# Chunk sums of two blocks in one product, and longer idle products in the routing

## What was changed

The chunk weights of two blocks are stacked in the 128 rows of one weight tile. ScalarE copies u of the odd block into rows 0 to 63 of `hu`, beside u of the even block in rows 64 to 127, and one product of 128 rows then adds both blocks to the chunk sum; it is issued two blocks later. The chunk weights are formed in the third and the seventh block (i is 2 and 6 in the loop) instead of ahead of the first sums. The zero fill of the old weight tile goes. In the routing the idle products become fp32r with 512 columns instead of f32 with 128, their counts change, and they stand in front of more of the waits.

```diff
--- before.py
+++ after.py
@@ -148,7 +148,7 @@
         pow_t = sb("pow_t", [S, 4, S])
         carry_w = sb("carry_w", [S, 10, S])
         carry_t = sb("carry_t", [S, 5, S])
-        chunk_w = sb("chunk_w", [P, L, S])
+        chunk_w = sb("chunk_w", [P, L // 2, S])
         stats = sb("stats", [P, L, NB, 6])
         mv1 = sb("mv1", [P, L, NB, 2])
         std = sb("std", [P, L, NB])
@@ -352,8 +353,6 @@
             pool.iota(token[:], pattern=[[1, L], [T, NB]], base=-NTOK, channel_multiplier=L,
                       allow_small_or_imprecise_dtypes=True).then_inc(s_const, 1)
 
-            pool.memset(chunk_w[0:S, :, :], 0.0).then_inc(s_const, 1)
-
 
             pool.wait_ge(s_wa, 3 * 16)
             pool.tensor_scalar(w_mix_h[:], w_mix_s[:], 1.0, 0.0, ALU.mult, ALU.add).then_inc(s_split, 1)
@@ -535,21 +534,22 @@
 
             def chunk_half(n):
 
-                copies(5 + n, [(chunk_w[S:2 * S, n * 8:(n + 1) * 8, :].rearrange("p k s -> p (k s)"),
-                                bank67[S:2 * S, n, :])])
+                both = bank67[S:2 * S, n, :].rearrange("p (k two s) -> p k two s", two=2, s=S)
+                copies(5 + 6 * n, [(chunk_w[(1 - m) * S:(2 - m) * S, n * 4:(n + 1) * 4, :], both[:, :, m, :])
+                               for m in range(2)])
 
             def carry_powers(n):
 
                 r = n // 2
                 if n % 2 == 0:
-                    copies(7 + n, [(carry_w[:, 3 * r + 1, :], bank[2][0:S, 0:S]),
+                    copies(6 + n, [(carry_w[:, 3 * r + 1, :], bank[2][0:S, 0:S]),
                                    (carry_t[:, 2 * r, :], bank[2][0:S, 2 * S:3 * S])])
                 else:
                     pairs = [(carry_w[:, 3 * r + 2:3 * r + 4, :].rearrange("p k s -> p (k s)"),
                               bank[2][0:S, 0:2 * S])]
                     if r < 2:
                         pairs.append((carry_t[:, 2 * r + 1, :], bank[2][0:S, 2 * S:3 * S]))
-                    copies(7 + n, pairs)
+                    copies(6 + n + n // 5, pairs)
 
             def high1(i, par, free):
                 act.wait_ge(s_xt, i + 1)
@@ -563,7 +563,11 @@
                 if free:
                     act.wait_ge(s_e, i - 1)
                     act.wait_ge(s_hu, i - 1)
-                act.activation(mix[:, par, :], bank[2][:, 0:BC], ACT.Identity, bias=bias_s[:, 0:1]).then_inc(s_us, 1)
+                last = act.activation(mix[:, par, :], bank[2][:, 0:BC], ACT.Identity, bias=bias_s[:, 0:1])
+                if par:
+                    last = act.activation(hu[0:S, bass.ds(i - 1, 1), :].rearrange("p o c -> p (o c)"),
+                                          bank[2][S:2 * S, 0:BC], ACT.Identity, bias=bias_s[S:2 * S, 0:1])
+                last.then_inc(s_us, 1)
 
             def sigmoid_a(i, par):
                 act.wait_ge(s_g, i + 1)
@@ -595,14 +599,16 @@
             gate_a(1, 1, False)
             high1(2, 0, True)
             sigmoid_a(1, 1)
-            chunk_half(0)
-            chunk_half(1)
             router_a(0)
             router_a(1)
             std1(2)
             for i in range(2, 8):
                 block_a(i, i % 2, True)
+                if i == 2:
+                    chunk_half(0)
                 carry_powers(i - 2)
+                if i == 6:
+                    chunk_half(1)
                 if i == 5:
                     std1(3)
             act.wait_ge(s_yc, 1)
@@ -773,7 +779,7 @@
                 tr = pow_t[:, 3, :] if r == 0 else carry_t[:, 2 * r - 1, :]
                 t2 = carry_t[:, 2 * r, :]
                 if n:
-                    pe.wait_ge(s_pcp, 6 + n)
+                    pe.wait_ge(s_pcp, 5 + n)
                 if n % 2 == 0:
                     one(bank[2][0:S, 0:S], tr, carry_w[:, 3 * r, :])
                     last = one(bank[2][0:S, 2 * S:3 * S], carry_w[:, 3 * r, :], tr)
@@ -805,7 +811,7 @@
                 if nth:
                     pe.wait_ge(s_us, i)
                 if 3 <= nth <= 8:
-                    pe.wait_ge(s_pcp, 4 + nth)
+                    pe.wait_ge(s_pcp, 3 + nth + nth // 8)
                 for k in range(KC):
                     last = three_pass(bank[2][:, 0:BC], (w_mix_h[:, k, :], w_mix_l[:, k, :]), xs(k), k == 0, k == KC - 1)
                 last.then_inc(s_u, 1)
@@ -821,10 +827,17 @@
 
                 wait_apart(pe, (s_us, i + 1), *([(s_rx, i)] if i else []))
                 for b in range(NB):
-                    pe.transpose(bank[5][:, b * NE:(b + 1) * NE],
-                                 mix[0:NE, par, b * NJ:(b + 1) * NJ], ident[0:NE, 0:NE])
-                pe.matmul(bank67[0:S, 0, 0:BC], chunk_w[:, i, :], mix[:, par, :],
-                          start=(i == 0), stop=(i == L - 1)).then_inc(s_e, 1)
+                    last = pe.transpose(bank[5][:, b * NE:(b + 1) * NE],
+                                        mix[0:NE, par, b * NJ:(b + 1) * NJ], ident[0:NE, 0:NE])
+                last.then_inc(s_e, 1)
+
+            def chunk_pair(m):
+
+                pe.wait_ge(s_us, 2 * m + 2)
+                pe.wait_ge(s_hu, 2 * m + 1)
+                pe.wait_ge(s_pcp, 5 if m < L // 4 else 11)
+                pe.matmul(bank67[0:S, 0, 0:BC], chunk_w[:, m, :], hu[:, 2 * m, :],
+                          start=(m == 0), stop=(m == L // 2 - 1)).then_inc(s_c, 1)
 
             turn_a(0, 0, False)
             turn_a(1, 1, False)
@@ -834,10 +847,7 @@
             turn_a(2, 0, True)
             products_a(1, 1, 1)
             pe.wait_ge(s_pcp, 4)
-            chunk_half(0)
-            chunk_half(1)
-            pe.wait_ge(s_pcp, 6)
-            pe.wait_ge(s_const, 10)
+            pe.wait_ge(s_const, 9)
             sums_a(0, 0)
             sums_a(1, 1)
 
@@ -866,13 +876,20 @@
                     turn_a(i + 1, (i + 1) % 2, True)
                 products_a(i, i % 2, i)
                 sums_a(i, i % 2)
+                if i == 2:
+                    chunk_half(0)
+                if i % 2 and i > 2:
+                    chunk_pair((i - 3) // 2)
                 if i < 8:
                     carry_powers(i - 2)
+                if i == 6:
+                    chunk_half(1)
                 if i == 7:
+                    pe.wait_ge(s_pcp, 11)
                     router_sums()
                 if i == 12:
                     output_weights()
-
+            chunk_pair(L // 2 - 1)
 
             for r in range(4):
                 terms = range(1, 4 if r < 3 else 2)
@@ -926,31 +943,35 @@
                 block_b(i, i % 2, i)
 
 
+            pe.wait_ge(s_const, 12)
+            pe.wait_ge(s_wsh, PIECES)
+
             def idle(count):
                 for _ in range(count):
-                    one(bank[5][:, 0:P], ones[:], ones[:])
-
-            idle(8)
-            for n in range(2, R_COUNT - 1, 2):
+                    one(bank[5][:, :], ones_r[:], wh[0][:, 0:512])
+
+            idle(10)
+            for n in range(1, R_COUNT):
                 pe.wait_ge(s_rt, n)
-                idle(3)
-            pe.wait_ge(s_const, 13)
+                idle(2 if n < R_COUNT - 1 else 1)
             pe.wait_ge(s_rt, R_COUNT)
             for h in range(2):
                 last = one(bank[0][:, 2 * h:2 * h + 2], onehot[:, h * P:(h + 1) * P], ones_r[:, 0:2])
             last.then_inc(s_cnt, 1)
-
-
+            idle(2)
             pe.wait_ge(s_tot, 1)
             for h in range(2):
                 pe.matmul(bank[1][:, 0:(NR + 1) * NE], total_m[:, h, :], place_r[:, h, :], start=(h == 0), stop=False)
             pe.matmul(bank[1][:, 0:NR * NE], tri_r[:], onehot[:], start=False, stop=True).then_inc(s_cnt, 1)
-            for n in range(2, 10, 2):
+            for n, count in ((1, 3), (6, 2), (7, 2), (8, 2), (9, 2)):
                 pe.wait_ge(s_rt, R_COUNT + n)
-                idle(3)
+                idle(count)
+            pe.wait_ge(s_pos, 1)
+            idle(4)
             for r in range(NR):
                 for n, step in enumerate(HOT):
                     if r == step.start:
+                        idle((0, 2, 6, 0, 0)[n])
                         pe.wait_ge(s_hot, n + 1)
                 if HOT_S.start <= r < HOT_S.stop and (r - HOT_S.start) % 4 == 0:
                     pe.wait_ge(s_hots, (r - HOT_S.start) // 4 + 1)
@@ -969,12 +990,11 @@
                                             xe[:, h, k * P:(k + 1) * P], ident[:])
                 last.then_inc(s_xet, 1)
 
+            idle(22)
             pe.wait_ge(s_ids, 1)
-
-
-            idle(16)
             pe.sem_inc(s_pj, 1)
             turn_x(0)
+            idle(6)
             for e in range(NE):
                 par = e % 2
                 first = pe.value_load(bounds[0:1, e:e + 1], min_val=0, max_val=NT - 1)
@@ -1102,9 +1122,9 @@
             place_u(L - 1, 1)
 
 
+            dve.wait_ge(s_c, L // 2)
             dve.memset(hu[0:S, 0, 0:1], 0.0)
             dve.memset(hu[0:S, 0, NJ:NJ + 1], 0.0)
-            dve.wait_ge(s_e, L)
             for b in range(NB):
```

(1 more changed line is left out.)

## What the kernel has to compute

```
# mixer: xl = layernorm(x)
u    = xl @ W_in + b_in                     # 64 states
gate = sigmoid(xl @ W_gate + b_gate)
h_t  = h_(t-1) @ A + u_t @ Bm               # a scan over the tokens of a sequence
y    = (h @ C.T + u @ D.T) * gate
x1   = x + y @ W_out + b_out
# experts: xl = layernorm(x1)
expert = argmax(softmax(xl @ router_w.T))   # one of 8
hid    = square(relu(xl @ expert_fc[expert]))     # 1024 wide
out    = x1 + hid @ expert_proj[expert].T
```

## Where the time went without the edit

| What | Value |
|---|---|
| time, median of 3 runs (lowest to highest) | 418.24 us (415.94 to 420.71) |
| the profiled execution: its own time, its span | 419.4 us, 417.7 us |
| TensorE busy, share of the span | 389.8 us, 93% |
| VectorE, ScalarE, GpSimd busy | 263.7, 219.8, 231.0 us |
| TensorE's share in the chain that ended last | 86% |
| TensorE busy from 50 to 65 us (first loop) | 15.00 of 15.00 us |
| TensorE busy from 155 to 160 us (routing) | 2.50 of 5.00 us |
| mean granted TensorE clock over the span | 0.976 |

### Profiler output for the unedited kernel

The page is one execution under the profiler, slowest core; times in us unless marked ns, Lnnn a source line. Parts: engine busy times, 40 slices in busy tenths (PEclk is TensorE's granted clock), DMA queues, the critical chain, the costliest instruction groups (busy, mean ns, idle before and its releaser), DMA issues.

```text
span 417.7 us, 8947 instructions
## 1 busy us (share of the span) xinstructions
PE 389.8 (93%) x2939; PEld 360.4 (86%) x2939; DVE 263.7 (63%) x552; ACT 219.8 (53%) x429; POOL 231.0 (55%) x241
## 2 busy tenths in 40 slices
PE   3979999999999668899999999999999999999994
PEld 2748788867777667899999999999999999999994
DVE  4869665336777874366676565666766566667662
ACT  2465754524343322565755756645854764585442
POOL 6093486514334224457684686774585576468444
PEclk9999999989999986899999999999999999999998
DMA  7930000000112550116162135161154116100221
GB/s 235 362 157 2 2 2 1 2 0 0 53 55 104 192 220 15 39 32 234 47 200 92 32 119 169 30 230 49 47 136 167 30 39 232 50 26 28 59 53 39
DMA packets 13766, 37.39 MB, mean 90 GB/s; under 512 B 2604, under 2 KB 8111, under 8 KB 11696
## 3 DMA queue, kind: packets, MB, share of 16 engines
q1 hardware_dynamic: 9312, 26.81, 18.0%
q0 software_dynamic: 4064, 10.20, 9.0%
q10 hardware_dynamic: 368, 0.08, 0.1%
HBM read 28.53 MB, written 9.60 MB: 91 GB/s over the span
## 4 chain that ended last, share of the span: by engine, by line
PE 86%; DVE 6%; ACT 3%; issue 2%; POOL 1%; DMA 1%; ACTq 0%; DVEq 0%; POOLq 0%
PE bank L744 24%; PE bank L745 22%; PE bank L746 22%; PE bank L749 9%; PE bank L968 2%; PE bank L826 2%; DVE xn L1046 1%; PE bank L791 1%; PE bank L959 1%; PE bank L883 1%; DMA ab_t_s<-ab_t_dram 1%; PE bank L824 1%; POOL xt_l L413 1%; DVE wh L1243 1%; ACT L520 1%
## 5 line engine op out<-in xcount | busy, mean ns | idle before, releaser
L744 PE MATMUL bank<-xe_h,wl 128*128 128x256 f32 x320 | 90.8, 284 | 1.5 <-DVE xe_l L1262 1.4
L744 PE MATMUL bank<-wh,hid_l 128*128 128x256 f32 x320 | 92.1, 288 | 0.0
L746 PE MATMUL bank<-xe_h,wh 128*128 128x256 f32 x320 | 90.6, 283 | 0.0
L745 PE MATMUL bank<-xe_l,wh 128*128 128x256 f32 x320 | 90.6, 283 | 0.0
L746 PE MATMUL bank<-wh,hid_h 128*128 128x256 f32 x320 | 90.5, 283 | 0.0
L745 PE MATMUL bank<-wl,hid_h 128*128 128x256 f32 x320 | 90.5, 283 | 0.0
L691 ACT ACTIVATE gate<-bank 128x512 f32<-128x512 f32 x80 | 47.6, 596 | 70.1 <-PE bank L746 70.1
L1269 DVE SCALAR_TENSOR_TENSOR bank<-bank,gate 128x512 f32<-128x512 f32 x80 | 55.9, 699 | 35.7 <-ACT gate L691 35.3
L379 POOL TENSOR_TENSOR wl<-wraw,wh 128x1024 fp32r<-128x1024 f32 x28 | 67.0, 2418 | 1.3 <-ACT wh L683 1.1
L744 PEld LDWEIGHTS bank<-xe_h,wl 128*128 128x128 f32 x320 | 61.4, 192 | 1.9 <-DVE xe_l L1262 1.6
L746 PEld LDWEIGHTS bank<-xe_h,wh 128*128 128x128 f32 x320 | 61.4, 192 | 0.0
(11 more groups left out here) (182 smaller groups left out, 728.8 us busy)
## 6 DMA issues: line engine op xcount, KB each, us to landing
wraw<-fc_dram SPq DMA_DIRECT2D x8, 1024.0 KB, 4.9
wraw<-proj_dram SPq DMA_DIRECT2D x8, 1024.0 KB, 5.0
x_rows<-rows SPq DMA_DIRECT2D x4, 1064.0 KB, 4.3
rows<-x_in_dram SPq DMA_DIRECT2D x6, 512.0 KB, 8.6
rows<-x_in_dram SPq DMA_DIRECT2D x4, 256.0 KB, 4.1
fetched<-x_rows,id_in POOLq DMA_INDIRECT x42, 2.9
out_dram<-gate,id_out POOLq DMA_INDIRECT x40
place_s<-place_dram SPq DMA_DIRECT2D x1, 264.0 KB, 6.6
```

What stands on the lines that cost most here:

```text
L744: pe.matmul(dst, lhs[1], rhs[0], start=start, stop=False)
L745: pe.matmul(dst, lhs[0], rhs[1], start=False, stop=False)
L746: return pe.matmul(dst, lhs[0], rhs[0], start=False, stop=stop)
```

## Timing with the edit

The kernel now needs 0.87% less time.

The kernel with the change takes 414.56 us (median of 9 runs, 413.06 to 416.26), against 418.24 us before on the same chip: a ratio of 0.9913, with a 95% interval from 0.9885 to 0.9941. A second set of runs on another chip gave 413.69 us against 418.44 us, 0.9897 (0.9867 to 0.9927). It is faster by about 1%, some 4 us.

The account below looks back on a forecast made before the run. It took a ScalarE chain as the bound until 28 us, then a full TensorE, and half clock in the routing. About minus 3.3 us there, minus 3 and 0.4 in the routing, gave 411.8 us, range 408 to 416.5.

Parts of the forecast that it names:

- The largest chance: Whole kernel: chance 0.71 of faster by over 1%, against 0.24 within 1% and 0.05 slower.
- First loop, forecast minus 3.3 us: First stage: shorter early ScalarE chain and fewer chunk sums on a full TensorE, together about minus 3.3 us.
- Up to block 3, forecast minus 1.8 us: First stage until 28 us: copies and sums leave ScalarE's chain, about 2.3 us; about half a microsecond returns waiting for copies.
- From block 3 to the end of the first loop, forecast minus 1.4 us: First stage: 13 sums become 8, minus 2.9 us; second weight product, plus 1.0; waits for odd blocks' second activation, plus 0.5.
- Routing, forecast minus 3.4 us: Routing: full clock ends slot products near 161.7, transposes start near 167.3, about minus 3 us; 0.4 us from the count.
- The way to no gain: Routing: clock halves anyway, 22 and 6 idle products take twice as long, delay transposes about 5 us; 420 us, no own chance.

## Looking back

### Why the prediction was right, and where it was too high

The forecast was 411.8 us, within 408 to 416.5; measured were 414.56 us. Direction and place of the gain were right; its size was forecast at 6.4 us and is 3.7 us (4.8 us on a second chip). The largest chance was given to a gain of over 1%; it came to 0.9%, and to 1.0% on the second chip. The forecast's own terms add up to minus 3.2 us for the first loop, where it says 3.3, and minus 3.4 us for the routing, so to 6.6 us.

The main cause of the measured outcome is two gains of like size. One is the routing, whose idle products now fill TensorE's waits: with it changed alone the kernel took 416.64 us against 419.1 us, a ratio of 0.9931. The other is the chunk sums of two blocks in one product, with the chunk weights formed later: with them changed alone it took 417.2 us, a ratio of 0.9941. How the second gain is shared between pairing and later weights is not shown; with the pairing kept and the weights formed early it took 415.58 us, against 413.69 us for the whole change beside it, with intervals of the ratios that overlap. What kept the sum smaller is in part the granted clock, which still fell to 1.2 GHz in both traced runs of the change, and whose mean was 0.993 at most in all 15 runs. With two gaps of the first loop filled by 12 further idle products the kernel takes 412.24 us (411.51 to 412.44) at a mean clock of 0.997. That this is so close to the forecast is partly luck: of the 6.9 us between its trace and that of the kernel before, the first loop gives 2.55 (forecast 3.3), the routing 3.1 (forecast 3.4), and 1.5 us lie in the second loop, of which the forecast had nothing.

- *First loop, forecast minus 3.3 us: mis-sized.* The profiled run gained 1.7. The step that failed is that full clock was taken for granted in the early part of the loop: the 18 products of block 3 ran at half clock and took 3.7 instead of 2.35 us, so that by the router transposes of block 3 the kernel was ahead by only 0.8 us (33.30 before, 32.48 after). With the gaps filled it was ahead there by 1.75 us (31.55). That the removed work makes the clock fall is not shown: with the routing changed alone, and the early work as before, it fell at 25.5 us in that kernel's trace. There it cost the first loop only 0.2 us: in the kernel before, TensorE stood idle for 1.21 us ahead of block 3's transposes, and in that trace no such wait was left, so the slower products seem to have filled it.
- *Up to block 3, forecast minus 1.8 us: near, but in part by luck.* The forecast took 2.3 us off ScalarE's early chain and gave 0.5 us back for a wait on the copies. ScalarE's square root did start 2.5 us earlier (26.70 before, 24.16 after), and block 3's products 2.1 us earlier (30.88 before, 28.77 after). Two larger terms that the forecast did not have nearly cancel in between. VectorE's normalisation behind the square root took 2.96 us before, beside a weight split of 2.34 us on GpSimd, and 1.16 us after, which gives another 1.8 us; and the weight product and the wait for ScalarE's copies ahead of block 3 took back 2.2 us and not 0.5.
- *From block 3 to the end of the first loop, forecast minus 1.4 us: too high.* It came to 0.9 us (48.66 before, 47.75 after; 47.86 with the gaps filled). TensorE's busy time there fell by 1.7 us (47.95 to 46.23), against 1.9 us in the forecast; but it stood idle for 1.5 us instead of 0.7, where the forecast allowed 0.5 us for waits. With shorter blocks another wait shows, in this timeline of the kernel after:

```profile
58.51 2.38 POOL L371 TENSOR_TENSOR wl<-wraw,wh 128x1024 fp32r<-128x1024 f32 x1
58.60 2.76 DVE L1066 TENSOR_SCALAR xn<-rows,mv,rstd 128x256 f32 x2
...
61.42 0.66 PE L797 MATMUL bank<-ident,xn 128*128 128x128 f32 x4 [0.97 <-DVE xn L1066]
```

  The first of the normalisation's two instructions starts 0.09 us behind GpSimd's weight split and ends 0.14 us behind it; where the split is not running, 0.7 us are enough for both (at 19.22 us in the same trace). TensorE waits 0.97 us for them. Before, the same normalisation took 2.78 us and TensorE had no idle time ahead of those transposes. The Trainium skill, page "SBUF — State Buffer", section "SBUF: two separate sides", says that GpSimd and certain VectorE instructions share a pair of ports under a lock that the one which starts first holds for its whole instruction. The start and end times here agree with that; no run took the collision away.
- *Routing, forecast minus 3.4 us: the mechanism held, and the size where the clock stayed up.* Three traces with the new routing at full clock take 29.2 to 29.3 us, 3.1 to 3.2 less than the 32.39 us before; in them the 22 idle products ahead of the transposes take 5.35 us (forecast 5.3) and end 0.2 to 0.3 us ahead of the normalised rows. The profiled run after, with one half-clock stretch behind the slot products, takes 30.26, a gain of 2.1. The forecast rise in clock shows in every run with the routing changed alone: 0.989 to 0.994 against 0.980 at most before.
- *The way to no gain, idle products at half clock that hold up the transposes by 5 us:* it came in part. They held them up to 0.8 us behind the normalised rows in the kernel after, 1.0 us in the trace with idle products of the old shape and 2.0 us in the one with the chunk weights formed early, and not at all in the three traces at full clock.
- *Not foreseen:* the execution profiled before had a half-clock stretch at 87 to 91 us, in the second loop, which took 1.3 us longer than after. It was absent where only the routing was changed, so a difference of two profiles overstated the gain (5.4 us against 3.7 and 4.8 by medians).

### What to carry to other kernels

A gain worked out at full clock can be lost in part where TensorE waits: in such a stretch the clock can be at half in one execution and at full in the next, whether or not the change took work out of it. So look at the granted clock behind each gap, and try filling the gaps with products that nobody reads; here the kernel took 412.24 us with two gaps of the first loop filled, against 413.69 and 414.56 us without in other sets of runs. The form of the filler did not matter here: f32 products of 128 columns did what fp32r products of 512 did in the same time. Follow a shortened chain to the next wait behind it before its gain is priced. Take a stage's gain from several executions, since clock stretches of some us come and go between runs of the same program.

### What the runs showed of the hardware

- The granted clock falls at different places in executions of the same program: at 28.3 to 31.8 us and 158 to 161.5 us in one trace of the changed kernel, and only at 23 to 26.5 us in the other. Up to 138 us the kernel before and the one with the routing alone changed are the same program; in its trace the former fell at 87 us, the latter at 25.5 us. The Trainium skill, page "TensorE: Matmul & The Clock Gate", section "What's actually happening", says that the number of slow products at the start of a kernel differs between runs of the same kernel. These traces show such a difference in the middle of one.
- Half-clock stretches came in lengths of about 3.4, 7, 10 and 13 us in these traces. TensorE's records fill nearly all of the long ones (12.99 of 13.00 us at a clock of 0.50 in the first loop of the trace with idle products of the old shape), so a fallen clock can last though the engine is busy by its records.
- An idle product of f32 with 128 columns takes about 0.24 us (16 records in 1.95 us, two for each), one of fp32r with 512 columns 0.25 us (10 in 2.49 us).
